# A graph network's first pooling: destinations turned two at a time, and skip products placed between the turns

## The chip, the cores and the metric

The kernel runs on one core of a Trainium2 chip. The metric is the device time of one execution in microseconds (us), the median of several runs; lower is better.

## The reference, cut to what matters

The input is a graph of 3125 nodes with 128 features each and 100,000 entries of edges (sources and sorted destinations). A first layer of two normalized graph convolutions is followed by a graph U-net of depth 3:

```
for i in range(3):                              # down
    x = relu(bn(gcn_conv(x, dn_W[i], ..., src, dst, mask, n)))
    xs.append(x)
    score = tanh((x * w).sum(-1) / norm(w))
    _, idx = top_k(score, n // 2)               # 3125 -> 1562 -> 781 -> 390
    x, src, dst, mask = x[idx], new_id[src], new_id[dst], mask & kept[src] & kept[dst]
x = relu(gcn_conv(x, bot_W, ...))
for i in range(3):                              # up, on the stored graphs
    x = concatenate([zeros.at[idx].set(x), xs[2 - i]], axis=1)
    x = relu(bn(gcn_conv(x, up_W[i], ...)))     # W has 256 rows: two halves
out = gcn_conv(x, out_W, ...)
```

A convolution sums scaled neighbour features, so it is a product of features with the adjacency matrix. A pooling picks the best half of the nodes, and the adjacency matrix has to be cut to those rows and those columns.

## The kernel before, in words

The adjacency matrix is held dense in fp8: 25 tiles of 128 source rows, each with 3200 destination columns (`adj`). A sum over neighbours is a run of matmuls "features tile (128x128, f16) by adjacency rows (128x448, fp8)", twice for each tile, since features are split in a high and a low f16 part. A "skip product" is such a matmul made early: it belongs to the up path's second half (`xs` through the lower half of the weights) and can run any time after the down convolution. `skip_sums(p, n0, n1)` (line 2832) issues products n0 to n1 of pass p. Pass 0 (blocks 0 to 2 of the columns, 150 products, banks 0 to 2 of PSUM) and pass 1 (block 3, 50 products, bank 7) are laid into the waits of the first pooling by the hand-written numbers of `SKIP_AHEAD`, `SKIP_ROUNDS` and `SKIP_PICK` (lines 2850 to 2852).

The first pooling (`below == 0`, level 0 to 1, 3125 to 1562 nodes) is done thus:

1. Search. VectorE (`pick`, from line 1681) narrows the threshold of the top half in eight rounds. In each it compares (line 1737), reduces (line 1741), TensorE adds over partitions (`totals`, line 2998), and VectorE reads it (line 1747). TensorE's queue holds between two totals some skip products (line 2845) and a few projections of node rows (line 3008). Then come the ranks (lines 2876 to 2881), the picking matrices (line 1853) and the matmuls at line 2896, from which VectorE writes `node_of` (line 1857), the numbers of the kept nodes.
2. Cut of the rows. GpSimd gathers the kept rows of `both_table` (adjacency row and node row, 3728 bytes each) with 13 indirect DMAs of 128 rows (line 839, `src_block`). They signal in three groups of 5, 4 and 4 (`store_groups`).
3. First turn ("half units"). What was gathered has kept sources in partitions and 3200 destinations in columns. TensorE turns it 128x128 by 128x128, fp8 rows as weights against an f16 identity (line 2938), into f32 in PSUM. ScalarE (line 2229) and VectorE (line 1681) take the units by turns (even units ScalarE, odd ones VectorE) and write fp8. There are 25 x 13 = 325 blocks in 82 units of at most 512 columns. Each engine has a ring of three PSUM banks. SyncE stores each of three source groups in two parts (line 735) into `half_table`, whose row is one destination with 1664 bytes. The turned rows of groups 0 and 2 share a buffer, so that units of group 2 wait until group 0 is stored.
4. Cut of the destinations. GpSimd gathers the kept rows of `half_table` in 13 indirect DMAs; each pair of them has one semaphore.
5. Second turn ("full units"). The 13 x 13 blocks are turned back (line 2947), four of them to a unit, 52 units, copied to fp8 in `packed_adj[1]`. After every tile n of destinations TensorE sums the degrees of tile n - 2 (`sum_degrees`, line 2912), 13 matmuls of one column. When all is done (`packed_deg`), VectorE makes the new scales (line 1864 on) and the next convolution starts.

TensorE's own order is: pass 0's products 86 to 150 before the first turn, all half units, pass 1's 50 products, the full units. ScalarE takes pass 0's three blocks out of PSUM (`take_skip`) before its first half unit, and the first turns on its banks wait for that. The turning loop of TensorE begins at line 2914 and reads, shortened:

```
for u in range(turns(below)):
    e, k, bank, _, _ = turn_unit(below, u)
    if u == len(halves): ... skip_sums(1, 0, skip_sizes(1))
    ... wait for the ring of three banks, for skip_out, for the gathers
    last = pe.matmul(psum[...], src_block(below, m).bitcast(FP8)[...], ident_h[:], ...)
```

Of the kernel before, what the change touches and what calls it, by code (L numbers as in the profile page):

```python
# [29 lines left out]
U32 = mybir.dt.uint32  # L30

# [74 lines left out]
TURN_BANKS = 3  # L106
# [3 lines left out]
BOTH_ROW = (932, 550)  # L110
assert all(BOTH_ROW[lv] >= ROW[lv] // 4 + NODE_ROW[lv] for lv in range(2))

# [6 lines left out]
def threes(tiles):  # L119

    return [(t, min(3, tiles - t)) for t in range(0, tiles, 3)]

# [11 lines left out]
def half_units(level):  # L134

    units = []
    for g, (m0, n) in enumerate(store_groups(level)):
        units += [(g, d, 1, 0, min(n, 4)) for d in range(LEVEL_TILES[level])]
        if n > 4:
            units += [(g, d, count, 4, n - 4) for d, count in fours(LEVEL_TILES[level])]  # L140
    return units


def half_parts(level):

    middle = LEVEL_TILES[level] // 8 * 4
# [52 lines left out]
def gnn_kernel(nc, a, out):  # L199
    with ExitStack() as ctx:  # L200
# [17 lines left out]
        half_table = [dram(f"half_table{lv}", (LEVEL_TILES[lv] * P, ROW[lv + 1] // 4), I32) for lv in range(PACKINGS)]  # L218
# [143 lines left out]
        gathered_dst = [(0, 416), (3850, 224)]  # L362
# [3 lines left out]
        half_at = ((3808, 7808), (6618, 8282), (6618, 7514))  # L366
# [125 lines left out]
        nodes_known = sem("nodes_known")  # L492
        rows_moved = relu_done = sem("rows_moved_or_relu_done")
# [79 lines left out]
        SKIP_PASSES = ((0, 0, 3, 0), (0, 3, 4, 7), (0, 4, BLOCKS, 0), (1, 0, 3, 0), (1, 3, 4, 3))  # L573
# [35 lines left out]
        def dst_block(level, n):  # L609

            at, words = gathered_dst[level]
            return region12[:, at + n * words:at + (n + 1) * words]
# [11 lines left out]
        def half_rows(level, g):  # L624

            words = store_groups(level)[g][1] * P // 4
            return r34(half_at[level][g % 2], LEVEL_TILES[level] * words).rearrange("p (d w) -> p d w", w=words)

        def turn_unit(level, u):
# [3 lines left out]
            bank = TURN_BANKS * e + k % TURN_BANKS  # L633
# [39 lines left out]
        def _(sp):  # L673
# [34 lines left out]
            with sp.If(general < 1):  # L708
# [14 lines left out]
                for lv in range(PACKINGS):  # L723
# [6 lines left out]
                    for g, (m0, n) in enumerate(store_groups(lv)):  # L730
                        for d0, d1 in half_parts(lv):
# [3 lines left out]
                            sp.dma_start(half_table[lv].rearrange("(d p) w -> p d w", p=P)[:, d0:d1, m0 * P // 4:(m0 + n) * P // 4],  # L735
# [57 lines left out]
        def _(pool):  # L793
# [42 lines left out]
            with pool.If(general < 1):  # L836
# [6 lines left out]
                for lv in range(PACKINGS):  # L843
# [83 lines left out]
        def _(dve):  # L927
# [724 lines left out]
            def unet(add_x, scale_rows):  # L1652
# [30 lines left out]
                def pick(level):  # L1683
# [168 lines left out]
                    for t0, t1 in pick_parts(level):  # L1852
# [5 lines left out]
                                    ).then_inc(nodes_known, 1)  # L1858

# [141 lines left out]
        def _(act):  # L2001
# [161 lines left out]
            with act.If(general < 1):  # L2163
# [988 lines left out]
```

## Time and profile before

| what | value |
|---|---|
| median of 3 runs | 1019.72 us (1019.04 to 1021.31) |
| the profiled execution's own time | 1018.97 us |
| its span | 1017.0 us |
| TensorE's mean granted clock | 0.978 of 2.4 GHz |
| busy: TensorE, its weight loads, VectorE, ScalarE, GpSimd | 907.3, 601.0, 590.3, 401.2, 62.9 us |
| first pooling, from the search's first total to the last degree sum | 621 to 711 us of the span |

Times in the profile are us from the start of the span, and line numbers are those of the kernel before. "PE" is TensorE's matmuls and "PEld" its weight loads, which overlap them; DVE is VectorE, ACT is ScalarE, POOL is GpSimd, SP is SyncE. The end of a matmul is modelled: a run of matmuls ends about 0.17 us later than the next one can start. The 1.97 us between the span and the device time lie outside the span.

### The profile page before, as it was taken

The numbers are of one execution on the slowest core, as the hardware profiler recorded it, in microseconds if no ns is written. First come the engines' busy times: TensorE is split into PE (matmuls) and PEld (weight loads), VectorE is DVE, ScalarE is ACT, GpSimd is POOL, SyncE is SP. The second block draws the span as 40 slices with busy tenths as digits, with TensorE's granted clock in tenths as the row PEclk, the third lists the DMA queues.
The fourth block names the chain that finished last, engine by engine and source line by source line (L and its number), as shares of the span: only waits on it lengthen the run. The fifth ranks groups of instructions, "written<-read, shape, count | busy, mean of one in ns | idle before, by whom it ended". The sixth has DMA issues, their size and how long they took to land.

```text
span 1017.0 us, 17626 instructions
## 1 busy us (share of the span) xinstructions
PE 907.3 (89%) x7247; PEld 601.0 (59%) x7247; DVE 590.3 (58%) x1557; ACT 401.2 (39%) x895; POOL 62.9 (6%) x84
## 2 busy tenths in 40 slices
PE   2347999999999999999999999998989687899997
PEld 1345666776765556775575576566545444456555
DVE  4789999995965972465212128384453464516311
ACT  0788999993554010165102013275214402122100
POOL 4000000000000000000000000404002200120000
PEclk9979999999899999999999999999999699999999
DMA  5010000003960002003000000784214300151002
GB/s 157 17 29 1 3 1 1 2 2 155 398 256 1 1 1 65 1 1 129 1 1 1 1 1 19 241 265 120 102 36 128 89 1 2 47 212 69 1 1 66
DMA packets 39505, 66.66 MB, mean 66 GB/s; under 512 B 3525, under 2 KB 27310, under 8 KB 38902
## 3 DMA queue, kind: packets, MB, share of 16 engines
q1 hardware_dynamic: 34464, 45.94, 13.1%
q0 software_dynamic: 4064, 17.86, 5.4%
q10 hardware_dynamic: 886, 1.61, 0.5%
q8 instruction: 61, 1.00, 0.4%
q14 instruction: 30, 0.25, 0.1%
HBM read 29.09 MB, written 36.32 MB: 64 GB/s over the span
## 4 chain that ended last, share of the span: by engine, by line
PE 61%; DVE 27%; ACT 4%; DMA 3%; issue 2%; POOL 1%; ACTq 0%; DVEq 0%; SPq 0%; POOLq 0%
PE psum L3121 26%; DVE region L1083 7%; PE psum L2616 7%; DVE region L1076 7%; PE psum L2504 7%; PE psum L2845 4%; DVE region L1681 2%; PE psum L2581 2%; PE psum L2409 2%; PE psum L2434 2%; PE psum L3069 1%; PE psum L2967 1%; DMA nodebuf<-in_x 1%; POOL region L839 1%; ACT nodebuf L2014 1%
## 5 line engine op out<-in xcount | busy, mean ns | idle before, releaser
L3121 PE MATMUL psum<-adj,region 128*128 128x448 fp8e4 (+1 forms) x1200 | 202.6, 329 | 1.1 <-DVE region L1920 1.0
L3121 PEld LDWEIGHTS psum<-adj,region 128*128 128x128 f16 x1200 | 116.5, 98 | 81.0 <-DVE region L1920 1.7
L2434 PE MATMUL psum<-region 128*128 128x200 bf16 (+2 forms) x1176 | 111.2, 229 | 27.3 <-DVE region L1083 19.0
L2434 PEld LDWEIGHTS psum<-region 128*128 128x128 bf16 x1176 | 93.4, 99 | 61.7 <-DVE region L1083 33.4
L1083 DVE TENSOR_TENSOR region<-iota_key,region 128x1200 bf16<-128x1200 bf16 x147 | 92.6, 702 | 0.0
L2071 ACT ACTIVATE adj<-psum 128x400 fp8e4<-128x400 f32 x196 | 86.5, 520 | 14.8 <-PE psum L2438 14.2
L2409 PE MATMUL psum<-adj,region 128*128 128x448 fp8e4 x350 | 92.1, 356 | 0.0
L1076 DVE TENSOR_TENSOR region<-iota_lo,region 128x3072 bf16<-128x3072 bf16 x49 | 86.9, 1774 | 5.2 <-PE psum L2438 5.0
L1948 DVE SCALAR_TENSOR_TENSOR region<-psum,unfit,region 128x448 f32<-128x448 f32 (+3 forms) x34 | 20.1, 622 | 107.7 <-PE psum L3121 98.4
L1681 DVE CAST region<-psum 128x512 fp8e4<-128x512 f32 (+2 forms) x87 | 46.6, 598 | 57.3 <-PE psum L2947 27.6
L3121 PE MATMUL psum<-region 128*128 128x448 fp8e4 (+3 forms) x452 | 76.8, 329 | 3.4 <-DVE region L1920 3.4
L2229 ACT ACTIVATE region<-psum 128x512 fp8e4<-128x512 f32 (+6 forms) x109 | 59.0, 593 | 46.0 <-PE psum L3008 17.6
L2054 ACT ACTIVATE region<-adj,below_full 128x3200 fp8e4<-128x3200 fp8e4 (+1 forms) x25 | 72.7, 2907 | 1.1 <-DVE region L1074 1.0
L2845 PE MATMUL psum<-adj,nodebuf 128*128 128x448 fp8e4 x350 | 70.6, 352 | 0.0
L2616 PE MATMUL psum<-adj,region 128*128 128x448 fp8e4 x350 | 69.2, 355 | 0.0
L2504 PE MATMUL psum<-adj,region 128*128 128x448 fp8e4 x350 | 67.8, 352 | 0.2 <-DVE region L1395 0.2
L2438 PE MATMUL psum<-ident 128*128 128x8 bf16 x392 | 67.4, 172 | 0.0
L3121 PEld LDWEIGHTS psum<-region 128*128 128x128 f16 x452 | 43.7, 98 | 35.3 <-DVE region L1920 3.9
L2322 ACT ACTIVATE region<-region,bn 128x512 f32<-128x512 f32 (+7 forms) x16 | 14.2, 948 | 124.3 <-DVE bn L1989 124.3
L839 POOL DMA_INDIRECT region<-both_table,node_of x20 | 18.9, 946 | 688.1 <-DVE node_of L1857 682.6
L1920 DVE SCALAR_TENSOR_TENSOR region<-psum,dcol,region 128x128 f16<-128x128 f32 x82 | 22.8, 344 | 63.9 <-ACT region L2229 63.9
L2229 ACT ACTIVATE region<-psum,dcol 128x128 f16<-128x128 f32 x82 | 23.1, 378 | 86.2 <-PE psum L3069 81.6
(376 smaller groups left out, 1268.6 us busy)
## 6 DMA issues: line engine op xcount, KB each, us to landing
both_table<-adj SPq DMA_DIRECT2D x1, 10000.0 KB, 28.7
adj_table<-adj SPq DMA_DIRECT2D x1, 10000.0 KB, 54.8
region<-dk_dram SPq DMA_DIRECT2D x2, 1568.0 KB, 7.3
both_table<-region SPq DMA_DIRECT2D x1, 2704.0 KB, 9.6
half_table<-region SPq DMA_DIRECT2D x2, 832.0 KB, 5.3
xs_dram<-nodebuf SPq DMA_DIRECT2D x1, 1600.0 KB, 5.2
nodebuf<-xs_dram SPq DMA_DIRECT2D x1, 1600.0 KB, 6.2
half_table<-region SPq DMA_DIRECT2D x2, 768.0 KB, 6.0
```

The costliest lines, as they stand in the source:

```text
L1076: nc.vector.tensor_tensor(hot_lo[:, r].rearrange("p c j n i -> p (c j) n i"), iota_lo[:].rearrange("p (o n) i -> p o n i", o=1).broadcast_ ...
L1083: nc.vector.tensor_tensor(hot_key[:, r, c, :, k0:k1, :], iota_key[:, k0:k1, :].rearrange("p (o n) i -> p o n i", o=1).broadcast_to((P, BAT ...
L2054: nc.scalar.activation(excess_junk[:, :, 0:c1 - c0], adj_dests[:, :, c0:c1], ACT.Relu, bias=below_full[:], accum_out=excess[:, n:n + 1], s ...
L2071: nc.scalar.activation(adj_dests[:, :, 2 * WIN * q:2 * WIN * (q + 1)], psum[:, q % BUILD_BANKS, 0:2 * KEYS].rearrange("p (j t) -> p t j", ...
L2229: copy = lambda to, source, **k: nc.scalar.activation(to, source, ACT.Copy, **k)
L2409: last = pe.matmul(psum[:, 6 + b % 2, 0:BLOCK], parts0[:, t, k, :], adj[:, t * PAD + b * BLOCK:t * PAD + (b + 1) * BLOCK], start=(n == 0), ...
L2434: pe.matmul(psum[:, q % BUILD_BANKS, i * KEYS + k0:i * KEYS + k1], hot_lo[:, r, c, j, :, i], hot_key[:, r, c, j, k0:k1, i], start=(n == 0) ...
L2438: last = pe.matmul(loops, ident16[:], ident16[:, at:at + WIN], start=False, stop=True)
L2504: last = pe.matmul(psum[:, b, 0:BLOCK], weight(t, k), adj[:, t * PAD + b * BLOCK:t * PAD + (b + 1) * BLOCK], start=(t == 0 and k == 0), st ...
L2616: last = pe.matmul(psum[:, b, 0:BLOCK], parts1[:, t, k, P:2 * P], adj[:, t * PAD + b * BLOCK:t * PAD + (b + 1) * BLOCK], start=(t == 0 and ...
L2845: last = pe.matmul(psum[:, bank + b, 0:width], skip_parts[level][:, t, k, :], rows, start=(t == 0 and k == 0), stop=(t == LEVEL_TILES[leve ...
L3121: last = pe.matmul(psum[:, b if b < BLOCKS else LAST_BANK, 0:width], here[:, t, k, :], rows, start=(t == 0 and k == 0), stop=(t == n_src - ...
```

## The change

The first turn of the first pooling handles two neighbouring destinations as one 2-byte element. `half_table[0]` now has 13 x 128 rows, one for a pair of destinations, with 1664 pairs of bytes (3328 bytes). TensorE turns the rows with `transpose` as bf16 (13 x 13 = 169 blocks; the last tile has 64 pairs), the PSUM holds 2-byte elements, and the two engines copy them as 16-bit integers. Groups of four source tiles turn two pair tiles to a unit (1024 elements), the group of five turns one (640): 13 + 7 + 7 = 27 units in place of 82, with rings of two banks, 3 and 4 for ScalarE, 5 and 7 for VectorE. SyncE stores pair tiles 0 to 6 and 6 to 13 of each group.

GpSimd gathers pair rows by `node_of >> 1`. In the second turn each 128x128 block takes two accumulated matmuls: even bytes against an identity with the columns of odd nodes zeroed (`only_even`), odd bytes against its complement (`only_odd`). VectorE makes both in `pick`.

The skip products are placed anew: two fewer in each of rounds 3, 4, 6 and 7, so pass 0 stands at 78 rather than 86 when the nodes are found; of the 72 left, 50 go ahead of the turning of group 0, 22 ahead of group 1, then 14 of pass 1 ahead of group 2 and 36 after the half units. Pass 1 uses bank 6 instead of 7. ScalarE's `take_skip(0)` moves behind the half units.

```diff
+def pair_ones():
+    return [(d, 1) for d in range(PAIR_TILES)]
+def pair_twos():
+    return [(d, min(2, PAIR_TILES - 1 - d)) for d in range(0, PAIR_TILES - 1, 2)] + [(PAIR_TILES - 1, 1)]
 def half_units(level):
+    if level == 0:
+        return [(g, d, count, 0, n) for g, (m0, n) in enumerate(store_groups(0)) for d, count in (pair_twos() if n <= 4 else pair_ones())]
 def half_parts(level):
+    if level == 0:
+        return ((0, 6), (6, PAIR_TILES))
...
-TURN_BANKS = 3
+TURN_BANKS = (((3, 4), (5, 7)), ((0, 1, 2), (3, 4, 5)))
-        SKIP_PASSES = ((0, 0, 3, 0), (0, 3, 4, 7), (0, 4, BLOCKS, 0), (1, 0, 3, 0), (1, 3, 4, 3))
+        SKIP_PASSES = ((0, 0, 3, 0), (0, 3, 4, 6), (0, 4, BLOCKS, 0), (1, 0, 3, 0), (1, 3, 4, 3))
...
+                    if lv == 0:
+                        pool.wait_ge(pairs_known, 1)
                     for n in range(tiles_up):
-                        gather(dst_block(lv, n).bitcast(I32), half_table[lv], node_of[:, lv, n:n + 1], rows_gathered[n // 2])
+                        gather(dst_block(lv, n).bitcast(I32), half_table[lv], node_of[:, 2 - lv, n:n + 1], rows_gathered[n // 2])
...  (VectorE, in pick, after node_of)
+                    if level == 0:
+                        dve.wait_ge(nodes_known, 1)
+                        v.tensor_scalar(node_of[:, 2, :].bitcast(I32), node_of[:, 0, :].bitcast(I32), 1, None, ALU.arith_shift_right).then_inc(pairs_known, 1)
+                        step(v.tensor_scalar(parity, node_of[:, 0, :].bitcast(I32), 1, None, ALU.bitwise_and))
+                        step(v.tensor_copy(odd, parity))
+                        dve.wait_ge(nodes_stored, DMA * len(NODE_STORES[0]))
+                        step(v.tensor_tensor(only_odd, every, odd..., ALU.mult))
+                        v.tensor_tensor(only_even, every, only_odd, ALU.subtract).then_inc(pairs_known, 1)
...  (ScalarE)
-                        take_skip((0, 2, 3)[below])
+                        if below > 0:
+                            take_skip((0, 2, 3)[below])
                             if u in (len(half_units(below)), len(half_units(below)) + 1):
                                 if below == 0:
+                                    take_skip(0)
                                     take_skip(1)
...  (TensorE)
-            SKIP_ROUNDS = ((36, 41, 46, 51, 56, 57, 62, 67), ...
-            SKIP_PICK = ((70, 72, 77, 86), (73, 75, 78, 86))
+            SKIP_ROUNDS = ((36, 41, 46, 49, 52, 53, 56, 59), ...
+            SKIP_PICK = ((62, 64, 69, 78), (73, 75, 78, 86))
+            SKIP_TURN, SKIP_LAST = ((78, 128), (128, 150)), 14
                 for u in range(turns(below)):
+                    if below == 0 and (u == 0 or u < len(halves) and halves[u][0] != halves[u - 1][0]):
+                        pe.wait_ge(nodes_known, level)
+                        g = halves[u][0]
+                        if g < len(SKIP_TURN):
+                            skip_sums(0, *SKIP_TURN[g])
+                        if g == 2:
+                            skip_sums(1, 0, SKIP_LAST)
                     if u == len(halves):
-                            skip_sums(1, 0, skip_sizes(1))
+                            skip_sums(1, SKIP_LAST, skip_sizes(1))
+                            pe.wait_ge(pairs_known, 2)
...
+                                if below == 0:
+                                    last = pe.transpose(psum[0:lanes, bank, at:at + P // 2].bitcast(BF16),
+                                                        src_block(0, m).bitcast(BF16)[:, d * P:d * P + lanes], ident16[:])
+                                    continue
...
+                            if below == 0:
+                                pairs = dst_block(0, n).bitcast(FP8).rearrange("p (s i) -> p s i", i=2)[:, m * P:(m + 1) * P, :]
+                                pe.matmul(to, pairs[:, :, 0], only_even[:, n, :], start=True, stop=False)
+                                last = pe.matmul(to, pairs[:, :, 1], only_odd[:, n, :], start=False, stop=True)
+                                continue
```

## Rows read from the trace of the kernel before

**Rows 1.** Chain that ended last, 630 to 711: start us, us, what.
```profile
637.23 0.95 PE psum L2845 x5
...
638.40 0.57 PE psum L2845 x3
638.97 0.17 PE psum L2876
...
644.23 12.14 PE psum L2845 x64
656.39 0.64 ACT region L2229
...
674.97 7.27 DVE region L1681 x12
682.31 4.33 DMA half_table<-region
...
687.40 0.97 POOL region L839
...
708.89 0.48 PE psum L2947 x8
709.40 0.90 DVE region L1681 x2
```

**Rows 2.** Timeline at the search's end: start us, us, engine, line, operation.
```profile
637.74 0.24 DVE L1771 TENSOR_SCALAR kept<-tiny,search 128x25 bf16<-128x25 f32 x1
```

**Rows 3.** Timeline of the turning: rows of the two copying engines and of line 2947.
```profile
657.73 16.43 DVE L1681 CAST region<-psum 128x512 fp8e4<-128x512 f32 x28 [13.30 <-PE psum L2938]
657.95 15.73 ACT L2229 ACTIVATE region<-psum 128x512 fp8e4<-128x512 f32 x29
...
703.87 1.55 PE L2947 MATMUL psum<-ident_h,region 128*128 128x128 f16 x13
...
706.65 0.89 PE L2947 MATMUL psum<-ident_h,region 128*128 128x128 f16 x13
707.38 0.44 PE L2912 MATMUL psum<-ones_col,region 128*128 128x1 f16 x12
...
707.70 0.89 PE L2947 MATMUL psum<-ident_h,region 128*128 128x128 f16 x13
```

**Rows 4.** Issue to landing, line 839: gathers 1, 5, 9, 13 of `both_table`, 1 of `half_table`.
```profile
DMA to landing us min/median/max: 4.0/4.0/4.0
DMA to landing us min/median/max: 6.6/6.6/6.6
DMA to landing us min/median/max: 6.2/6.2/6.2
DMA to landing us min/median/max: 5.8/5.8/5.8
DMA to landing us min/median/max: 3.1/3.1/3.1
```

**Rows 5.** Stretches: us, busy of five engines, granted clock, DMA share, GB/s.
```profile
658.00:661.00 3.00, 3.00 (x51) 2.65 (x49) 3.00 (x6) 3.00 (x8) 2.39 (x3) 1.00 1.02 383
670.00:673.00 3.00, 3.00 (x42) 2.25 (x40) 3.00 (x6) 3.00 (x6) 0.00 (x0) 1.00 1.12 342
673.00:676.00 3.00, 2.73 (x38) 2.09 (x38) 2.80 (x5) 2.32 (x6) 0.00 (x0) 1.00 1.18 312
...
703.00:706.00 3.00, 3.00 (x54) 3.00 (x52) 1.78 (x4) 2.16 (x4) 0.38 (x1) 0.58 0.45 129
...
790.00:792.00 2.00, 0.00 (x0) 0.00 (x0) 0.00 (x0) 0.00 (x0) 0.86 (x1) 0.71 0.72 284
```

**Rows 6.** Nearest rows to what is new: wide add on VectorE, strided weights, f32 transposes.
```profile
L1926 DVE TENSOR_TENSOR region<-ident,dcol 128x1664 f32<-128x1664 f32 x1 | 1.9, 1892 | 0.0
...
642.83 0.45 PE L2896 MATMUL psum<-found,region 128*128 128x13 f16 x12 [0.22 <-DVE region L1853]
...
988.50 1.47 PE L2961 MATMUL psum<-ident,region 128*128 128x128 f32 x12
```

More of the change, by code:

```diff
@@ L30 @@
 U32 = mybir.dt.uint32
+U16 = mybir.dt.uint16
 P = 128
@@ L217, in gnn_kernel @@
         adj_table = dram("adj_table", (LEVEL_TILES[0] * P, ROW[0] // 4), I32)
-        half_table = [dram(f"half_table{lv}", (LEVEL_TILES[lv] * P, ROW[lv + 1] // 4), I32) for lv in range(PACKINGS)]
+        half_table = [dram("half_table0", (PAIR_TILES * P, ROW[1] // 2), I32), dram("half_table1", (LEVEL_TILES[1] * P, ROW[2] // 4), I32)]
         both_table = [dram(f"both_table{lv}", (LEVEL_TILES[lv] * P, BOTH_ROW[lv]), F32) for lv in range(PACKINGS)]
@@ L365, in gnn_kernel @@
         packed_adj.append(packed_adj[2])
-        half_at = ((3808, 7808), (6618, 8282), (6618, 7514))
+        half_at = ((3380, 7540), (6618, 8282), (6618, 7514))
+        only_even, only_odd = (r34(832 * k, 832).bitcast(F16).rearrange("p (t n) -> p t n", n=P) for k in range(2))
         node_rows = [r34(0, LEVEL_TILES[lv] * NODE_ROW[lv]).rearrange("p (t f) -> p t f", f=NODE_ROW[lv]) for lv in range(3)]
@@ L609, in dst_block @@
         def dst_block(level, n):
-            at, words = gathered_dst[level]
-            return region12[:, at + n * words:at + (n + 1) * words]
+            if level == 1:
+                return region12[:, 3850 + n * 224:3850 + (n + 1) * 224]
+            return r34(3380 + 832 * n, 832) if n < 9 else region12[:, 832 * (n - 9):832 * (n - 8)]
         def up_block(level, t):
@@ L632, in turn_unit @@
             k = (before(ACT_TURNS, level) if e == 0 else before(DVE_TURNS, level)) + u // 2
-            bank = TURN_BANKS * e + k % TURN_BANKS
+            banks = TURN_BANKS[level][e]
+            bank = banks[u // 2 % len(banks)]
+            if level == 0 and u < len(halves):
+                g, d0, count, at, n = halves[u]
+                lanes = P if d0 + count < PAIR_TILES else PAIR_TAIL
+                to = half_rows(0, g).bitcast(U16)[0:lanes, d0:d0 + count, :]
+                return e, k, bank, to, psum[0:lanes, bank, 0:count * n * P // 2].bitcast(U16).rearrange("p (d n) -> p d n", d=count)
             if u < len(halves):
@@ L1858, in pick @@
                                     ).then_inc(nodes_known, 1)
+                    if level == 0:
+                        dve.wait_ge(nodes_known, 1)
+                        v.tensor_scalar(node_of[:, 2, :].bitcast(I32), node_of[:, 0, :].bitcast(I32), 1, None, ALU.arith_shift_right).then_inc(pairs_known, 1)
+                        parity = slot_parts[:, 0, 0:packed_tiles]
+                        step(v.tensor_scalar(parity, node_of[:, 0, :].bitcast(I32), 1, None, ALU.bitwise_and))
+                        odd = slots_of[:, 0, 0:packed_tiles]
+                        step(v.tensor_copy(odd, parity))
+                        dve.wait_ge(nodes_stored, DMA * len(NODE_STORES[0]))
+                        every = ident_h[:].rearrange("p (o n) -> p o n", o=1).broadcast_to((P, packed_tiles, P))
+                        step(v.tensor_tensor(only_odd, every, odd.rearrange("p (t o) -> p t o", o=1).broadcast_to((P, packed_tiles, P)), ALU.mult))
+                        v.tensor_tensor(only_even, every, only_odd, ALU.subtract).then_inc(pairs_known, 1)
                 def packed_degrees(level):
@@ L2921, in pack @@
                         if below == 0:
-                            skip_sums(1, 0, skip_sizes(1))
+                            skip_sums(1, SKIP_LAST, skip_sizes(1))
+                            pe.wait_ge(pairs_known, 2)
                         else:
                             skip_rows()
-                    if k >= TURN_BANKS and e == 0:
-                        pe.wait_ge(act_turned, k - TURN_BANKS + 1)
-                    elif k >= TURN_BANKS:
-                        pe.wait_ge(dve_turned, k - TURN_BANKS + 1)
-                    if e == 0 and u // 2 < TURN_BANKS:
-                        pe.wait_ge(skip_out, (0 if below == 0 else SKIP_OUT[1]) + bank + 1)
+                    ring = len(TURN_BANKS[below][e])
+                    if u // 2 >= ring and e == 0:
+                        pe.wait_ge(act_turned, k - ring + 1)
+                    elif u // 2 >= ring:
+                        pe.wait_ge(dve_turned, k - ring + 1)
+                    if below == 1 and e == 0 and u // 2 < ring:
+                        pe.wait_ge(skip_out, SKIP_OUT[1] + bank + 1)
                     if u < len(halves):
```

20 lines of the change are left out of this document (15 added, 5 removed).

## The prediction, made before the result was known

> **What bounds the kernel now.** I read the chain that ended last first, in the stretch of the first pooling. It runs through one thing after another, with no engine the bound of the whole: TensorE's skip products until 656.4, the copying of the first turn until 682.2, the last store, GpSimd's gathers, and the second turn until 710.9 (the last degree sum follows the last copy at 710.3 and takes 0.5) [rows 1]. Second, the timeline. In the first turn 28 copies of 512 columns take VectorE 16.43 us, 0.587 each, and 29 take ScalarE 15.73, 0.542 each; both run without a gap, so the copies are what 657 to 682 waits for [rows 3]. In the second turn TensorE needs 0.055 us for a block (0.89 us for 13, of which 0.17 is the modelled end) and a new tile of destinations begins each 1.05 us (706.65, then 707.70 [rows 3]), against one gather each 1.25 us. There the gathers and, at the end, TensorE share the bound. Third, the landings of gathers [rows 4] and the stretches with clock and bytes [rows 5]: the DMA moves 383 GB/s under gathers alone and 312 to 342 under stores of 512-byte pieces.
>
> **Part 1: fewer products in the rounds.** A search round is VectorE's chain, and TensorE's totals start some 0.05 us after VectorE's reduce, so the products taken from rounds 3, 4 and 6 buy nothing. Only the last round is late: `kept16` is ready at 637.98 [rows 2], and the tile sums start at 638.9 behind 5 products, 2 projections and 3 more products [rows 1]. Two of the first 5 go, each 0.19 us (12.14/64): -0.4 us. `node_of` is then known at 644.1.
>
> **Part 2: the first turn.** The sources now arrive 0.4 us earlier too. The gathers are issued each 1.25 us from 645.2, and the fifth, ninth and thirteenth land 6.6, 6.2 and 5.8 us after issue [rows 4]: 656.8, 661.4 and 666.0 before, 656.4, 661.0 and 665.6 now. TensorE does 50 products meanwhile (9.5 us, until 653.6) and sits idle 2.8 us. ScalarE's three blocks no longer stand ahead of the first unit; that was 0.64 us [rows 1], but the landing at 656.8 would have held it as long, so I count nothing.
>
> The copies: elements of two bytes, so 21,600 columns of them for 41,600. No row has a copy of 1024 2-byte elements; I take the same time for an element as in the 512-column copies, thus 1.17 us on VectorE and 1.08 on ScalarE. Blocks: no row has a bf16 transpose. The bounds are 0.055 us (a block of line 2947 at full clock [rows 3]) and 0.12 us (12 f32 transposes in 1.47 us [rows 6]); I take 0.055, nearest in kind, and keep the other for a rival. Group 0: ScalarE has 7 units of 640, 7 x 0.68 = 4.8, and 0.45 for the first fill: 656.4 to 661.6, TensorE free at 660.9. Its 22 products take 4.2: 665.1. Group 1: VectorE has three full units and a half one, 4.1, and 0.6 first fill: 669.8, TensorE free at 668.4. Fourteen products, 2.7: 671.1. Group 2: 4.5: 675.6 in place of 682.2. The 36 last products end at 682.
>
> VectorE's masks: two operations of 1664 elements, at most 1.89 us each by the f32 one in [rows 6], and three small ones of 0.2. They lie in the 13.3 us in which VectorE waited for the first unit [rows 3]. Without that cover they would cost 4.4. GpSimd waits for the shifted number only, which is ready 10 us before half_table is stored. `take_skip` of both passes falls in the wait for gathers, 677 to 683: nothing.
>
> **The queue of stores.** The last store moves 7 x 128 x 1024 bytes, 0.92 MB, against 0.85 MB in 4.33 us [rows 1]: 4.5 us alone, landing at 680.2. But stores now meet the last source gathers, and from 658 on 2.5 MB of gathers and 5.5 MB of stores are to be moved. At 383 GB/s that is 21 us, 679; at 312 to 342 it is 23.5 to 25.7, 681.5 to 683.7 [rows 5]. The pieces are 1024 to 1280 bytes and not 512, so I stay near the upper rate and take 680.6, and 0.75 to the first gather as before (686.6 to 687.4): 681.3. So 6.1 us of the first turn's saving reach the gathers.
>
> **Part 3: the second turn gives it back.** A gather brings 426 KB and not 213. Between 3.1 us for 213 and 4.0 for 477 KB [rows 4] lies 3.9. The second gather, issued at 682.6, lands at 686.5. Each tile of destinations has 26 matmuls at 0.055, 1.43 us, and its degree sums, 0.33 (1.05 less 0.72): 1.76 us, more than the 1.25 of a gather. TensorE is the bound from its first block: 13 x 1.43 + 11 x 0.33 = 22.2, until 708.7. That the weights are every second byte costs nothing by the 12 strided f16 weights in 0.45 us, 0.17 of it the end [rows 6]. The copies (VectorE 1.2 us a tile) and the ring of two banks are hidden under 1.76. Then the tail, from the end of the last block at 709.2 before to 710.9, 1.7: 710.4.
>
> **The clock.** TensorE idles from 682 to 686.5. In the second pooling such an idle stretch took the clock to 1.2 GHz (0.71 and falling at 790 to 792 [rows 5]); at 703 to 706 it stood at 0.58, and there 13 blocks took 1.55 us in place of 0.89 [rows 3]. Two tiles were hit by it, which cost 1.3 us in all; that is some 3.4 us of low clock. Here it falls on work that is the bound. I take 3.4 us at half speed, 1.7 us: 712.1, with 0 and 3.4 us of cost as ends.
>
> **The sum.** The stage ends at 712.1 for 710.9: +1.2 us. Nothing after it differs (level 1 keeps its units, banks and store). On the profiled execution's 1018.97 us (span 1017.0 and 1.97 outside) that is 1020.2; the median stands 0.75 above that execution, so I forecast 1020.9 for the median, +0.1%. A measurement of this kernel can tell 0.2%, 2.0 us, from no change. My own range for this case is 1018.8 to 1023.
>
> A rule against it: the Trainium skill, "TensorE: Matmul & The Clock Gate", Part 4 (PE-mode transpose), says that transposes don't count as activity for the clock gate. No stretch in this trace has transposes alone long enough to show it. What it would do is the first rival. "VectorE: DVE Perf Modes", Why PSUM operands drop a tier, lets a 2-byte copy out of PSUM run at two elements a cycle; no row shows that. By it VectorE's units would take 0.6 us, but ScalarE keeps its half of each group at 1.08, and the sum would fall by some 0.5 us.
>
> **The rivals.**
>
> Cold turns (slower; 0.18). Transposes, or the 2.8 us idle ahead of them, leave TensorE at 1.2 GHz: a block of transposition is 0.107 to 0.12. Groups of 65, 52 and 52 blocks then take 7.0, 6.2 and 6.2 us and not 5, 4.7 and 4.5, and a third of the 36 products between them at double time adds 2.3. It decides from where a unit of 8 blocks for each engine (1.7 us a pair) is slower than a copy (1.17). The first gather starts at 687, the stage ends at 717.5: +6.5, 1026.3. For it: the idle time ahead. Against: at 658 to 673 fp8 blocks with the same duty kept the clock at 1.00 [rows 5].
>
> The queue is the bound (slower; 0.16). Stores and gathers together run at 312 to 342 GB/s; the last store lands at 683.7 and the stage ends 3.1 later than forecast: 1024.
>
> It pays (faster; 0.20). Stores flow at 383 or better, landing at 679; TensorE recovers its clock at once (0 for 1.7), and 2-byte copies are cheap (0.5): 1.6 + 1.7 + 0.5 = 3.8 earlier, 708.3: 1017.1. For it: both copying engines shed half their work, 12 us. Against: 22.2 us of TensorE work cannot begin ahead of the second gather.
>
> It doesn't do what it says: weights at every second byte load at half speed or worse (0.03). 0.11 us for each of 338 blocks would add some 18 us: 1039.
>
> **How the numbers follow.** The forecast's case has 0.40, and 0.03 is left for what I don't see. Faster by over 0.2%: 0.17 of the case that pays, 0.01 of the forecast's, 0.02 unseen, 0.20. Slower: 0.18 + 0.15 + 0.03, 0.07 of the forecast's case and 0.01: 0.44. The rest, 0.36, within 0.2%. The range of 8 in 10 reaches from the paying case's time to the cold turns': 1016.8 to 1026.8.
>
> **What would show it.** Right: first unit's copy at 656.5 to 657, last copy of the first turn near 675.6, first pair gather at 681.3, then 26 blocks and 13 sums each 1.76 us without waiting for a gather, clock low from about 686 to 690, the last sum at 712. Wrong in part 2: copies above 1.2 us or transposes above 0.1; in the queue: a last store more than 6 us in flight; in part 3: TensorE waiting for gathers after the first pair. The forecast falls if the first gather is issued before 679 or after 684, or a tile of the second turn takes other than 1.7 to 1.9 us at full clock.

## Result: 0.5% slower, most of it in the stage that was changed

The kernel after takes 1024.99 us (median of 6 runs, 1024.38 to 1025.34) against 1019.38 (6 runs, 1017.77 to 1021.31): 1.0053 times, interval 1.0042 to 1.0064. In a later comparison it was 1024.29 against 1019.19, 1.0044 (1.0022 to 1.0066). The time lies in the range of 8 in 10 (1016.8 to 1026.8), but not in the narrower one that the prediction gives for its likeliest case (1018.8 to 1023); that case, +1.2 us, was 4.4 us too small. The profiled execution took 1025.15 us with a span of 1023.4, so 6.4 us over before's 1017.0 are to be found in its trace. Two places hold them. At the end of the first pooling the last degree sum is ready at 715.20 for 710.94 (+4.26), and at 838 the same instruction of the third pooling's search is +4.16. The other 2.2 us come right behind that search. These are two single executions: the medians lie 5.6 and 5.1 us apart and not 6.4.

The page of after:

```profile
span 1023.4 us, 17528 instructions
...
PE 906.3 (89%) x7260; PEld 601.5 (59%) x7260; DVE 582.9 (57%) x1534; ACT 385.7 (38%) x868; POOL 64.5 (6%) x84
```

VectorE and ScalarE are busy 7.4 and 15.5 us less than before, TensorE 1.0 us less, at a mean granted clock of 0.974 for 0.978; none of it shortens the span.

The new steps are these lines: half turns are transposes at L2997, their copies L1711 (VectorE) and L2270 (ScalarE), stores L763, gathers L867, the two products of the second turn L3013 and L3014, degree sums L2960, skip products L2888. First the chain that ended last, in the same stretch as [rows 1] (start, us, what):

```profile
651.55 5.67 DMA region<-both_table,node_of
657.27 0.47 PE psum L2997 x5
657.76 4.47 ACT region L2270 x7
662.25 11.40 DMA half_table<-region
673.70 0.90 issue
...
677.02 5.40 DMA half_table<-region
682.57 0.70 issue
683.28 0.97 POOL region L867
684.25 0.30 issue
684.55 5.08 DMA region<-half_table,node_of
...
713.86 0.70 DVE region L1711
714.56 0.14 issue
714.70 0.48 PE psum L2960 x13
715.20 0.18 DVE tiny L1905
```

Copies no longer stand in it for long. In their place are a store 11.40 us in flight, the next one of 5.40, and a pair gather of 5.08. The first pair gather starts 39.20 us behind the node numbers (644.08); before it was 43.14 (687.40 [rows 1] less 644.26). So 3.9 us reach it and not the 5.9 foreseen (681.3 less 644.1 is 37.2). The timeline of the engines says who waited. First the node numbers and the last degree sum's reader, before and then after, then the new steps:

```profile
644.26 0.17 DVE L1857 TENSOR_SCALAR node_of<-psum 128x13 uint32<-128x13 f32 x1 [0.58 <-PE psum L2896]
710.94 0.17 DVE L1864 TENSOR_SCALAR tiny<-psum 128x13 f32<-128x13 f32 x1 [0.65 <-PE psum L2912]
```
```profile
644.08 0.17 DVE L1887 TENSOR_SCALAR node_of<-psum 128x13 uint32<-128x13 f32 x1 [0.58 <-PE psum L2940]
644.79 1.89 DVE L1898 TENSOR_TENSOR region<-ident_h,slots_of 128x1664 f16<-128x1664 f16 x1
646.71 1.03 DVE L1899 TENSOR_TENSOR region<-ident_h,region 128x1664 f16<-128x1664 f16 x1
...
645.00 2.50 POOL L867 DMA_INDIRECT region<-both_table,node_of  x1 [620.08 <-DVE node_of L1887]
647.80 0.94 POOL L867 DMA_INDIRECT region<-both_table,node_of  x1 [0.30 <-issue]
...
657.27 4.22 PE L2997 MATMUL psum<-ident,region 128*128 128x128 bf16 x65 [3.33 <-DMA region<-both_table,node_of]
...
666.25 0.69 DVE L1711 COPY region<-psum 128x1024 uint16<-128x1024 uint16 x1 [4.62 <-PE psum L2997]
...
673.67 1.29 DVE L1711 COPY region<-psum 128x1024 uint16<-128x1024 uint16 x2 [4.44 <-DMA half_table<-region]
```

GpSimd's first gather takes 2.50 us while VectorE makes the two masks; the next, beside no mask, takes 0.94. 65 transposes take 4.22 us, copies of 1024 elements 0.69, and the third group's copies wait for a store (in brackets, the idle time ahead and what ended it). And the stretches, as in [rows 5]:

```profile
658.00:661.00 3.00, 3.00 (x51) 2.63 (x47) 2.42 (x5) 3.00 (x6) 2.39 (x3) 1.00 1.01 408
664.00:667.00 3.00, 3.00 (x36) 2.18 (x34) 0.69 (x1) 0.31 (x1) 0.00 (x0) 1.00 1.07 412
673.00:676.00 3.00, 1.57 (x26) 1.29 (x23) 1.36 (x3) 2.33 (x3) 0.00 (x0) 1.00 0.98 349
685.00:688.00 3.00, 0.00 (x0) 0.00 (x0) 0.00 (x0) 0.00 (x0) 2.39 (x3) 0.71 0.83 242
688.00:691.00 3.00, 1.23 (x13) 1.26 (x13) 0.19 (x1) 0.00 (x0) 2.09 (x4) 0.50 0.99 342
691.00:694.00 3.00, 3.00 (x38) 3.00 (x37) 1.77 (x3) 1.01 (x3) 2.39 (x3) 0.65 0.86 289
657.98:682.42 24.44, 23.01 (x230) 15.66 (x228) 7.42 (x13) 11.97 (x17) 5.39 (x6) 1.00 0.97 354
```

The DMA moves up to 412 GB/s in a stretch of 3 us, with its 16 engines busy throughout (the column before the last, about 1), and 354 GB/s on average from 657.98, the start of the prediction's count of bytes, to the last store's landing (the last row). That is 8.7 MB and not the 8.0 foreseen. TensorE's clock falls to half while it waits for the second gather and is back at about 693. The other 2.2 us of the span: the same idle matmuls of 448 columns, before and then after.

```profile
843.74 2.82 PE L2967 MATMUL psum<-adj,ident_h 128*128 128x448 fp8e4 x14 [0.48 <-issue]
```
```profile
847.91 5.41 PE L3036 MATMUL psum<-adj,ident_h 128*128 128x448 fp8e4 x14 [0.45 <-issue]
```

### The profile page after: what moved, and what is told of

The parts are those of the page before. It is cut to its first block, busy times and chain, and to the rows that moved or that the text cites. A ratio compares the mean times of both kernels' runs of the same rounds, so it can differ in the third digit from the quotient of the medians.

```text
span 1023.4 us, 17528 instructions
## 1 busy us (share of the span) xinstructions
PE 906.3 (89%) x7260; PEld 601.5 (59%) x7260; DVE 582.9 (57%) x1534; ACT 385.7 (38%) x868; POOL 64.5 (6%) x84
## 4 chain that ended last, share of the span: by engine, by line
PE 60%; DVE 25%; ACT 6%; DMA 5%; issue 2%; POOL 1%; ACTq 0%; DVEq 0%; SPq 0%; POOLq 0%
PE psum L3190 26%; DVE region L1113 7%; PE psum L2547 7%; DVE region L1106 7%; PE psum L2659 7%; PE psum L2888 2%; PE psum L2624 2%; DMA half_table<-region 2%; PE psum L2452 2%; PE psum L3036 2%; ACT region L2270 1%; PE psum L2477 1%; PE psum L3138 1%; DMA nodebuf<-in_x 1%; PE psum L3013 1%
## 5 line engine op out<-in xcount | busy, mean ns | idle before, releaser
L2270 ACT ACTIVATE region<-psum 128x128 fp8e4<-128x128 f32 (+9 forms) x82 | 43.7, 578 | 89.7 <-PE psum L2997 23.7
L2888 PE MATMUL psum<-adj,nodebuf 128*128 128x448 fp8e4 x350 | 71.0, 352 | 0.3 <-DVE node_of L1887 0.3
L867 POOL DMA_INDIRECT region<-both_table,node_of x20 | 20.5, 1023 | 696.4 <-DVE node_of L1887 690.9
L2270 ACT ACTIVATE region<-psum,dcol 128x128 f16<-128x128 f32 x82 | 23.1, 377 | 86.3 <-PE psum L3138 81.6
L1711 DVE CAST region<-psum 128x512 fp8e4<-128x512 f32 (+1 forms) x46 | 28.8, 647 | 46.7 <-PE psum L3014 20.0
```

The source lines that it names most:

```text
L2270: copy = lambda to, source, **k: nc.scalar.activation(to, source, ACT.Copy, **k)
L2888: last = pe.matmul(psum[:, bank + b, 0:width], skip_parts[level][:, t, k, :], rows, start=(t == 0 and k == 0), stop=(t == LEVEL_TILES[leve ...
```

## Experiments

Lengths below run from the node numbers to the last degree sum, since the profiles differ by 2.2 us in when the node numbers are known (643.2 to 645.4). "Gather" is the start of the first pair gather behind the node numbers, "later" what a kernel's span has over before's beyond its lag at 838.

| kernel | gather | length | lag at 838 | later | ratio to before (interval) |
|---|---|---|---|---|---|
| before | 43.14 | 66.68 | 0 | 0 | 1 |
| after | 39.20 | 71.12 | 4.16 | 2.2 | 1.0053 (1.0042, 1.0064) |
| after_again | 39.40 | 71.38 | 4.31 | 2.2 | 1.0044 (1.0022, 1.0066) |
| masks_late | 37.53 | 70.34 | 4.83 | 2.5 | 1.0063 (1.0046, 1.0080) |
| third_buffer | 39.06 | 70.92 | 4.70 | 2.2 | 1.0071 (1.0049, 1.0093) |
| warm_wait | 38.91 | 68.94 | 1.26 | 1.2 | 1.0045 (1.0031, 1.0059) |
| all_three | 37.57 | 67.70 | 1.15 | 2.2 | 1.0030 (1.0013, 1.0048) |
| rounds_back | 38.60 | 69.98 | 2.82 | 2.2 | 1.0054 (1.0039, 1.0069) |
| extra_store | 41.46 | 73.28 | 5.53 | 2.3 | 1.0079 (1.0055, 1.0103) |
| one_matmul | 39.43 | 66.50 | | | 1.0799 (1.0780, 1.0819) |
| before_rounds | 44.64 | 67.78 | 0.18 | 0.0 | 1.0018 (1.0002, 1.0034) |
| before_shift | | 65.75 | 2.24 | 2.2 | 1.0027 (1.0015, 1.0039) |
| before_warm | | 65.31 | -0.72 | 1.2 | 1.0001 (0.9992, 1.0009) |

**masks_late**: the two mask operations are made on VectorE after the first turn's last copy.

```diff
-  (in pick, behind node_of)  step(v.tensor_tensor(only_odd, ...)); v.tensor_tensor(only_even, ...)
+  if level == 0 and u == len(half_units(0)):
+      step(v.tensor_tensor(only_odd, ...)); v.tensor_tensor(only_even, ...)
```

> The changed kernel, with VectorE's two wide mask operations (1.89 and 1.03 us) moved from the 2.5 us after node_of to its wait for the second turn. Theory A (GpSimd's first gather, 2.50 us long for 0.95, was held up by those two operations on VectorE): the first gather takes 0.95 again, every source gather is issued 1.55 us sooner, group 0 lands at about 655.7 for 657.2, and the stage ends at most 1.5 us sooner; by the store queue (theory B) some of it is lost, so -0.5 to -1.5 us, about 1024.0. Rival: the first gather is long for another reason (its first table, its first use after a long idle): it stays at 2.5 and the time stays at 1025.0.

GpSimd's rows of masks_late:

```profile
645.95 0.94 POOL L867 DMA_INDIRECT region<-both_table,node_of  x1 [620.59 <-DVE node_of L1894]
647.20 0.95 POOL L867 DMA_INDIRECT region<-both_table,node_of  x1 [0.31 <-issue]
```

Its node numbers, the end of its chain to the first pair gather, and the stretch to the last store's landing:

```profile
645.04 0.17 DVE L1894 TENSOR_SCALAR node_of<-psum 128x13 uint32<-128x13 f32 x1 [0.58 <-PE psum L2943]
```
```profile
675.61 6.11 DMA half_table<-region
...
682.57 0.98 POOL region L867
```
```profile
658.94:681.72 22.78, 22.73 (x220) 15.14 (x217) 9.69 (x14) 11.21 (x17) 4.14 (x5) 1.00 0.96 352
```

The first gather takes 0.94 us again, so the masks did hold it. The pair gather comes 37.53 us behind the node numbers, 1.7 us sooner than after's and within 0.4 of the 37.2 foreseen. The queue is no faster (352 for 354 GB/s), but from the same point behind the node numbers (13.9 us) it has 8.0 MB to move and not 8.7, for the gathers ahead have moved more by then. The length shrinks by 0.8 only: TensorE's idle time starts 2.4 us sooner and lasts 7.43 us for 6.69, its clock is low for longer (0.66, 0.50, 0.50 and 0.63 in the four stretches of 3 us from 683), and the second turn runs in it. In the medians nothing of it is seen.

**third_buffer**: the third group's copies go to a buffer of their own, free since the gathered rows were moved.

```diff
+  if level == 0 and g == 2:
+      return region12[:, 0:PAIR_TILES * 4 * P // 2]...
-  dve.wait_ge(half_stored[g % 2], half_saved(level, g - 2))
+  dve.wait_ge(rows_moved, 2)          (ScalarE the same)
```

> The changed kernel, with group 2's turned rows in a buffer of their own (where group 0's gathered rows were, free once GpSimd has moved the node rows), so that group 2's copies no longer wait for group 0's stores. Theory B (the second store of group 0, 11.4 us in flight behind gathers, holds ScalarE and VectorE until 673.7): copies of group 2 start at about 671.7, the last store leaves 2 us sooner, the first pair gather is issued at about 681.3 for 683.3 and the time is 1.5 to 2 us shorter, 1023.2. Rival (the bytes in the queue are the bound, not the wait): the last store leaves sooner but lands when it did, 682.4, and the time is within 0.5 us of 1025.0.

VectorE's last copies start at 672.80, as soon as TensorE has filled their bank, where after's waited until 673.67 for the store; the last store is issued at 675.69 and then takes 7.04 us. The gather is 0.14 us earlier. So the rival is right: the wait for the buffer cost nothing of its own, and what is issued sooner lies in the queue for longer.

**warm_wait**: 33 matmuls into a free bank between the last skip products and the second turn.

```diff
+  for _ in range(33):
+      pe.matmul(psum[:, 0, 0:BLOCK], ident_h[:], adj[:, 0:BLOCK], start=True, stop=True)
```

> The changed kernel with 33 dummy matmuls (6.3 us) in TensorE's wait for the first pair gathers, 682.9 to 689.8. Theory C (the idle wait lets the clock fall to 1.2 GHz, and the first 31 blocks of the second turn take 0.107 for 0.055 us): the second turn starts at full clock and the stage ends 1.6 us sooner. The low stretch at 846 to 853 in the third level's search, which the kernel before does not have, may move or go, another 0 to 2.2 us: 1021.5 to 1023.4. Rival: the clock has to do with what the blocks are and not with the wait; it falls in the second turn all the same and nothing is gained.

Its stretches:

```profile
685.00:688.00 3.00, 3.00 (x17) 1.57 (x16) 0.00 (x0) 0.00 (x0) 2.09 (x4) 1.00 0.80 267
688.00:691.00 3.00, 3.00 (x43) 2.35 (x41) 1.18 (x2) 0.83 (x2) 2.39 (x3) 1.00 0.92 342
```

The clock stays at 1.00 (2.4 GHz) and the length falls by 2.2 us. The idle stretch was what lowered it. Of the 2.2 us, 1.6 are the clock's, as foreseen (from TensorE's first matmul of the second turn to the last sum 23.87 us for 25.43); the other 0.6 lie ahead of that matmul. The same profile has a low stretch that after doesn't have, in group 0's transposes:

```profile
657.06 5.68 PE L3000 MATMUL psum<-ident,region 128*128 128x128 bf16 x65 [3.30 <-DMA region<-both_table,node_of]
```

They take 1.5 us longer than after's, and yet the pair gather is no later (38.91 for 39.20).

**one_matmul**: the second turn leaves out the odd bytes, so half of its products; the packed adjacency is then another one, and later searches take a different course (1100 us). Only the first pooling is read.

```diff
-  pe.matmul(to, pairs[:, :, 0], only_even[:, n, :], start=True, stop=False)
-  last = pe.matmul(to, pairs[:, :, 1], only_odd[:, n, :], start=False, stop=True)
+  last = pe.matmul(to, pairs[:, :, 0], only_even[:, n, :], start=True, stop=True)
```

> The changed kernel without the second matmul of each block of the second turn (the odd bytes are left out, so part of the adjacency matrix is missing). Theory D (the doubled matmuls, 1.78 us a tile, make TensorE the bound of the second turn from its first tile): a tile takes 1.05 us when its gather is there, the gathers of 1.25 us bound it, and the stage ends with the last gather (683.3 + 15.0 + 5 landing, and 1 tile, copy and sums, 2.5): 706 for 715.2, so -9 us, 1016. Rival (the larger gathers hold it anyway, at 426 KB each): tiles wait for gathers at about 1.6 us each and only 2 to 4 us are gained, 1021 to 1023.

TensorE's rows of one_matmul in the second turn:

```profile
698.88 0.89 PE L3013 MATMUL psum<-region 128*128 128x128 f16 x13
700.05 0.45 PE L2960 MATMUL psum<-ones_col,region 128*128 128x1 f16 x12 [0.28 <-DVE region L1711]
...
700.39 0.89 PE L3013 MATMUL psum<-region 128*128 128x128 f16 x13
```

The length is 66.50, 4.6 us less. A tile takes 1.51 us (698.88 to 700.39) for after's 1.78, and now TensorE waits 0.28 us in each for a VectorE copy. So the doubled products bound the second turn, but with the copies 0.27 us a tile behind them. Both forecasts missed: theory D had the gathers as the next bound and 9 us gained, the rival had them too, at 2 to 4 us; the next bound is VectorE's two copies a tile.

**all_three**: the three edits together, with 22 warming matmuls for 33.

```diff
+  (masks behind the first turn, region12 for g == 2, range(22) warming matmuls)
```

> The kernel after with three causes taken away together: VectorE's two mask instructions later than the gathers' issues, a buffer of its own for the third group's copies, and 22 warming matmuls ahead of the wait for the first pair gather. Singly their medians against before were 1.0063, 1.0071 and 1.0045, against 1.0053 for after; in the profiles the stage from the node numbers to its last degree sum took 70.3, 70.9 and 68.9 us, against 71.1 for after and 66.7 for before. Theory (each term stands alone): 71.1 - 0.8 - 0.2 - 2.2 = 67.9 us for the stage, still 1.2 over before, the whole at 1021 to 1022.5. Rival (the masks' and buffer's gains are taken back in the queue, since the stores then queue behind the same gathers): 68.9 us, the whole as warm_wait, 1023.4.

67.70 us long, 0.2 less than the sum of the single gains leaves; the first theory is right. The pair gather comes at 37.57, as in masks_late and in none of the kernels that make the masks early. With the clock kept up, the masks and the buffer are worth 1.2 us of length (68.94 in warm_wait). It stays 1.0 us longer than before, and slower in the medians.

**rounds_back**: the turning alone, with the skip products where they were.

```diff
-  SKIP_ROUNDS = ((36, 41, 46, 49, 52, 53, 56, 59), ...   SKIP_PICK = ((62, 64, 69, 78), ...   SKIP_TURN = ((78, 128), ...
+  SKIP_ROUNDS = ((36, 41, 46, 51, 56, 57, 62, 67), ...   SKIP_PICK = ((70, 72, 77, 86), ...   SKIP_TURN = ((86, 128), ...
```

> The kernel after with the eight skip products put back into the last search rounds of the first pooling (and two into the picks), so that 14 fewer stand at the waits for the first source group's landing: the turning alone is the changed one. Theory (the prediction's step 1): the tile sums come 0.2 to 0.4 us later against the node numbers' start than after, and TensorE, which waits 3.3 us for the first group anyway, starts its first half turns no earlier; the whole is 0.2 to 0.4 us longer than after, at 1025.2 to 1025.6, which five rounds may not tell from after. Rival (the moved products delay the turning: they stand on TensorE between group 0 and group 1): the first pair gather comes earlier against the node numbers than after (39.2 us) by up to 1.5 us, the whole at 1023.5.

Eight fewer products stand ahead of the first turn (42 for 50), not the 14 of the text above. Measured inside one execution, from `kept` to the tile counts takes 1.42 us here and in before 1.43 (637.74 to 639.17), in after 1.04 (637.94 to 638.98): the 0.4 us of the second edit, shown. TensorE waits 4.81 us for the first group instead of 3.33, and its clock is at 0.52 at 658 to 661: 65 transposes take 5.63 us for 4.22. Yet the gather comes 0.6 us sooner, with a last store of 5.03 us: perhaps since the later copies meet a queue that has moved on. So the 0.4 us of the second edit doesn't show in the stage: from `kept` to the last degree sum rounds_back takes 76.5 us and the two profiles of after 77.3 and 77.5. The total can't be told from after's.

**before_rounds**: the second edit alone, on before.

```diff
-  SKIP_ROUNDS = ((36, 41, 46, 51, 56, 57, 62, 67), ...   SKIP_PICK = ((70, 72, 77, 86), ...
+  SKIP_ROUNDS = ((36, 41, 46, 49, 52, 53, 56, 59), ...   SKIP_PICK = ((62, 64, 69, 78), ...
```

> The kernel before with the second edit alone: eight skip products moved from the first pooling's last search rounds to behind its picks, where 50 in place of 42 now stand ahead of the first half turn. Theory: the tile sums come 0.4 us earlier, and TensorE, which ended the 42 at 656.4 with the group landed at 656.8, ends the 50 at 657.5 (8 x 0.19 later, less 0.4): the stage from the node numbers to the last degree sum takes 67.8 in place of 66.7 us and the whole is 0.5 to 0.8 us longer, at 1020.6 if before has 1020.0. Rival (the products lengthen the search itself, so that each of the rounds gains): the tile sums come 1 us or more earlier and the whole is 0.5 us shorter.

From `kept` to the counts 1.05 us; 72 products stand ahead of the first turn for before's 64 (the text above counts 50 for 42), and the first half turns start at 657.98. The length is 67.78, as expected: +1.1 for -0.4. On the kernel before, TensorE has no wait to put the eight products in, and the edit costs more than it gives.

**extra_store**: one more store of 768 KB from a constant, behind the first group's two.

```diff
+  sp.dma_start(spare_table.rearrange("(d p) w -> p d w", p=P), adj[:, 0:6 * 1024]...).then_inc(spare_out, DMA)
```

> The kernel after with one more store of 768 KB (6 x 128 pieces of 1024 bytes, to a table that nobody reads) issued behind the first source group's two stores, at about 662.5: the bytes in the queue are raised and nothing that the engines compute. Theory (the DMA's bytes decide when the last store lands, 656 to 682): at 385 to 400 GB/s the last store of the half table lands 2.0 us later than after, the first pair gather is issued 41.2 us behind the node numbers and not 39.2, the whole at 1027. Rival (the copies' chain decides, and the queue has room behind it): the last copy stays where it is, the first pair gather comes within 0.5 us of after's, the whole as after, 1025.

The chain of extra_store:

```profile
662.78 10.35 DMA half_table<-region
...
676.50 7.29 DMA half_table<-region
684.64 0.97 POOL region L872
```

The gather comes at 41.46, 2.06 and 2.26 us later than in the two profiles of after; 0.79 MB at 385 GB/s are 2.0 us. The last copies don't move (last store issued 33.3 us behind the node numbers, 32.9 and 32.0 in the two profiles of after). The bytes in the queue set the first gather, not the copies.

**before_shift**: before, with 35 for 12 idle matmuls at the next pooling.

```diff
-  DEGREE_SPINS = {2: 12, 3: 14, 4: 14}
+  DEGREE_SPINS = {2: 35, 3: 14, 4: 14}
```

> The kernel before with 23 more idle matmuls of 448 columns at the head of the next pooling's degree stage (35 in place of 12), by 0.19 us each a delay of 4.3 us, about what the changed turning adds; nothing else is changed. After lost 4.2 us in the turning and 2.2 more between 843 and 856 us, where its clock fell to 0.50 behind the third pooling's search and before's did not. Theory (that dip comes from the shift in time alone): the granted clock falls here too between 843 and 858, and the whole is 6 us or more longer than before, at 1025.2 to 1026. Rival (the dip has another cause, or none that repeats): the clock stays at 1.00 there, and the whole is 4.3 longer, at 1023.5.

Its stretch 848 to 850, and below it before's:

```profile
848.00:850.00 2.00, 2.00 (x7) 0.80 (x6) 2.00 (x7) 1.20 (x5) 0.00 (x0) 0.50 0.02 4
```
```profile
848.00:850.00 2.00, 1.76 (x6) 0.78 (x5) 0.31 (x1) 0.00 (x0) 0.00 (x0) 1.00 0.03 8
```

The clock falls here too, and the later 2.2 us come with it, though nothing was changed but the time. (The lag at 838 is 2.24 and not 4.3, mostly since in this execution the dip at 702 to 706 [rows 5] did not come and the last degree sum was ready at 709.52 for 710.94.) The median is 3.5 us over before's, not 6 or more.

**before_warm**: before, with nine matmuls ahead of the wait for its fourth pair gather.

```diff
+  if below == 0 and g == 0 and n == 6:
+      for _ in range(9):
+          pe.matmul(psum[:, bank, 0:BLOCK], ident_h[:], adj[:, 0:BLOCK], start=True, stop=True)
   pe.wait_ge(rows_gathered[n // 2], rows_arrived(below, n // 2))
```

> The kernel before with nine idle matmuls of 448 columns ahead of the second turn's wait for its fourth pair gather, where TensorE stands idle 1.97 us and the clock is then granted at half for 3.4 us [two turns at 1.55 in place of 0.89 us]. Theory (the idle stretch lowered the clock): the two turns take 0.9, the stage ends 1.3 us earlier, the whole at 1018.0. Rival (another load lowers it, or the nine last longer than the wait): no dip removed or a later one in its place, the whole at 1019.3 to 1020.

The clock is 1.00 at 702 to 706 and the length 65.31, 1.4 us less. But before_shift had no dip there either, without the nine matmuls (65.75), so one profile doesn't show that they took it away. The median is before's, 1020.03 to 1020.06: in this profile the node numbers came 1.2 us later than before's, and the later dip came (1.2 us). No version beats before.

**after_again**: the kernel after a second time.

> The kernel after, nothing changed, for a second profile beside one of before_rounds: of its 6.4 us in the first profile 4.2 stood in the first pooling and 2.2 behind the third pooling's search, where its clock fell to 0.50 for 6.7 us. Theory (the second is the execution's, not the change's; the kernel before with nine idle matmuls more had such a dip too): the first part is 3 to 4.4 us again by the length from the node numbers to the last degree sum (70 to 71.1 against 66.7), and the dip comes in both kernels or differs in length. Rival (the change moves the later stage into the dip): after_again shows it at full length, 6 us or more, and before_rounds, which isn't shifted, shows none.

71.38 us, and the idle matmuls behind the third search are slow again (clock 0.50 at 848 to 850); before_rounds, not shifted, has none. In the profiles the rival is right: the 2.2 us come with the change, by way of the time at which the later stage runs. It isn't the lag alone, for before_warm, which ran 0.72 us ahead of before, had a dip of 1.2; and how often an execution of before has it the profiles can't say.

## Why the forecast was right in kind and too small

The kind was right: TensorE's doubled products and the low clock give back what the first turn gains, and the whole is a little slower. The span grew by 6.4 us for 1.2, and three terms that were too small hold these 5.2: 1.8 for the masks, 1.2 for the pair gather, 2.2 for the clock behind the third search. That the range held is luck in part: its upper end, 1026.8, comes from the cold turns, which were not what made the kernel slow.

**Part 1**, -0.4 us: right as a step (1.43 to 1.04). In this execution `kept` was ready 0.2 us later, so that the node numbers came 0.18 earlier, and rounds_back shows no gain of it in the whole.

**Source landings**: the step that failed in the first turn. The masks were costed at nothing under VectorE's 13.3 us of waiting. VectorE did wait, but GpSimd did not have the first gather out until 647.50; foreseen was 0.95 us for it, and it took 2.50. The other twelve were issued 1.55 us later, and the group landed at 657.22 for 656.4. With the masks moved the first pair gather comes at 37.53 and 37.57 us (masks_late, all_three) against the 37.2 foreseen; with the masks early, in six profiles with nothing added to the queue, it comes at 38.60 to 39.43. Beside the row: the Trainium skill, "GPSIMD Engine Reference", 1. Specifications, says that GpSimd shares its SBUF interfaces with VectorE, and names contention under operations with two SBUF inputs; both masks are such, and the trace agrees (2.50 to 0.94 us with the masks away). It was the rule to look for, and I had not.

**Copies and blocks**: a transpose took 0.060 to 0.064 us for 0.055 (the next products start 4.16 us behind the first of 65, 3.12 behind the first of 52), a copy of 1024 0.69 on VectorE for 1.17. The last copy ended at 677.0 for 675.6, of which 0.8 us is the late landing and the rest the third group's wait for its buffer, which the prediction did not have and which cost the gather nothing (third_buffer).

**The queue**: the rate was right, the bytes were not. I took 8.0 MB from 658 on and a last store landing at 680.6, which is 22.6 us or 354 GB/s; measured are 354 GB/s, but 8.7 MB, and a landing at 682.4, +1.8; with 0.86 to the gather for 0.75, +2.0. third_buffer and extra_store show that bytes set the landing. The missing 0.65 MB, 1.8 us at that rate, are source gathers that were to be through by 658: masks_late has 8.0 MB at 352 GB/s. So the landing was late by the masks and not by the queue. "The queue is the bound", 1024, met the time, but by luck: it has 312 to 342 GB/s and a landing at 683.7, neither of which came, and nothing of the clock behind the third search.

**The pair gather**: 3.9 us taken from landings of before with half the traffic, 5.08 measured (3.9 lay between rows of a lightly loaded queue; the later rows of [rows 4] have 5.8 to 6.6 for 477 KB). The gather lands at 689.63 for 686.5, +3.1, and the last sum is at 715.2 for 712.1, +3.1. So the masks, with the 0.1 between store and gather, and this gather are the whole error of this stage.

**The second turn**: right. 1.78 us a tile for 1.76, no wait for a gather after the first pair, and the clock low from about 686.3 to 693.1: 31 matmuls at 0.107 for 0.055, +1.6 for 1.7. The stretch was twice as long as the 3.4 us that I took, but half of it lay ahead of the work.

**"Nothing after it differs"**: wrong, by 2.2 us. The work didn't differ, but its clock did. 1.2 foreseen, 3.1 in the first pooling and 2.2 there are 6.5; the span shows 6.4.

**Cold turns** did not come in the two profiles of after: at 658 to 661 TensorE did transposes alone at a granted clock of 1.00, behind 3.33 us of idle time. They came in four others, where group 0's 65 transposes took 5.6 to 5.7 us: warm_wait (behind 3.30 us of idle time), extra_store (3.41), one_matmul (4.21) and rounds_back (4.81). There the rival had its price wrong, +6.5: in the three of them that add no bytes the first pair gather came at 38.60 to 39.43, for 39.20 and 39.40 in after. By the Trainium skill, "TensorE: Matmul & The Clock Gate", Part 4 (PE-mode transpose), transposes don't count as activity. These traces don't bear that out: in extra_store TensorE did nothing but transposes from 656.45 on, its clock fell at about 657.0 and was back at 1.00 at about 660.4, with the transposes still running. The other rule weighed, the Trainium skill's "VectorE: DVE Perf Modes", Why PSUM operands drop a tier, held: 1024 elements of 2 bytes take VectorE 0.69 us, as 512 of f32 do in the same trace. It gave nothing, since the queue was behind it.

Left open: why the later dip costs 2.2 to 2.5 us at some lags (1.15 among them), 1.2 at others (1.26 and -0.72) and nothing at 0 and 0.18; why the clock fell in group 0's transposes behind 3.30 us of idle time and not behind 3.33; and how much of the medians' spread the later dip makes.

## What to carry to other kernels

When a faster step ends in a store that meets other transfers, count the bytes from the first gather to the last store at the rate that the queue keeps over the whole stretch (354 GB/s here, not the 412 of its best 3 us), let whatever delays the first gather delay the last landing, and take the next transfer's time from a row with the queue full. When an edit doubles one engine's work behind the wait, that work cannot start sooner than the wait ends, and the clock that fell in it is paid there. Ask of each "hidden" operation not only whether its own engine was free, but who shares memory access with it.

## What the runs showed of the hardware

- Two VectorE operations of 1664 f16 elements, both inputs in SBUF, held a GpSimd gather that was being issued: 2.50 us in after, 0.94 in masks_late.
- A copy of 1024 2-byte elements out of PSUM takes VectorE 0.69 us, as long as 512 f32 to fp8 in the same trace (0.69); ScalarE takes 1.02 for the first and 0.60 for the second.
- Transposes alone ran at a granted clock of 1.00 at 658 to 661 in after, and the clock rose from half to full under them in extra_store at about 660.4.
- Weights at every second byte cost nothing: 26 blocks and 13 sums in 1.78 us.
- The same work 130 us later ran with a clock dip worth 2.2 to 2.5 us in eight profiles with a lag of 1.15 to 5.5 us, with one worth 1.2 in two (lags 1.26 and -0.72), and without one in two (0 and 0.18).
- From 13.9 us behind the node numbers to the last store's landing the DMA moved 354 and 352 GB/s (after, masks_late), whether 8.7 or 8.0 MB were left.
